# Attention stage: row-maximum units dealt unevenly over the key steps, and each sum of probabilities issued right behind a product group

**Profile.** One profiled execution on the slowest core, in us unless ns is written; L12 is line 12 of the kernel. 1 busy time (PEld: TensorE's weight loads), 2 busy tenths in 40 slices (PEclk: granted clock), 3 DMA queues, 4 the chain that ended last, 5 costly groups with the idle time before them and its releaser, 6 DMA issues. The chain is left out here.

```text
span 4118.9 us, 62117 instructions
## 1 busy us (share of the span) xinstructions
PE 3733.3 (91%) x17724; PEld 2220.5 (54%) x17724; DVE 2366.2 (57%) x4632; ACT 1540.5 (37%) x2628; POOL 1978.2 (48%) x977
## 2 busy tenths in 40 slices
PE   6889999499699999999999999999996659999998
PEld 3677777377444444444434444444432448888887
DVE  3344534344498787777777777778851852222222
ACT  2111111122016565555656555656665111111111
POOL 1343443343216666565656666666665543333333
PEclk8899999799769999999999999999998889999999
DMA  6432231445620222211222212222001951000000
GB/s 228 130 113 70 70 108 46 147 169 196 181 61 12 58 58 61 58 39 28 60 58 58 61 23 45 60 58 58 12 9 58 317 179 42 31 31 31 31 31 31
DMA packets 178959, 320.84 MB, mean 78 GB/s; under 512 B 53795, under 2 KB 70339, under 8 KB 168775
## 3 DMA queue, kind: packets, MB, share of 16 engines
q1 hardware_dynamic: 170437, 311.39, 26.3%
q10 hardware_dynamic: 8256, 6.29, 0.6%
HBM read 219.44 MB, written 103.95 MB: 79 GB/s over the span
## 5 line engine op out<-in xcount | busy, mean ns | idle before, releaser
L1293 POOL TENSOR_TENSOR probs<-probs 128x1024 f32<-128x1024 f32 x512 | 1221.0, 2385 | 868.2 <-ACT probs L1194 868.2
L1194 ACT ACTIVATE probs<-ps 128x512 f32<-128x512 f32 x2048 | 1127.0, 598 | 768.6 <-PE ps L1115 473.2
L1231 DVE TENSOR_REDUCE mx<-ps 128x1 f32<-128x512 f32 x1344 | 886.4, 685 | 183.2 <-PE ps L1109 183.2
L1115 PE MATMUL ps<-q,k 128*128 128x512 f32 x2048 | 898.4, 444 | 39.1 <-ACT probs L1194 29.9
L1109 PE MATMUL ps<-k,q 126*128 126x512 f32 x2048 | 847.3, 427 | 52.2 <-DMA v<-v_d 32.0
L1115 PEld LDWEIGHTS ps<-q,k 128*128 128x128 f32 x2048 | 382.2, 188 | 811.3 <-ACT probs L1194 688.1
L1227 DVE CUSTOM_DVE_ANT_0 trash<-ps,wide 128x512 f32<-128x512 f32 x704 | 475.1, 687 | 157.5 <-PE ps L1109 130.1
L1125 PE MATMUL ps<-probs,v 128*32 128x512 f32 x4096 | 548.9, 608 | 7.3 <-ACT cx L1178 6.8
L1109 PEld LDWEIGHTS ps<-k,q 126*128 126x128 f32 x2048 | 403.8, 197 | 150.4 <-DVE mx L1227 47.6
L1801 POOL TENSOR_TENSOR u_lo<-u,u_hi 128x512 fp32r<-128x512 f32 x128 | 176.0, 1377 | 447.9 <-DVE u_hi L1751 447.9
L1252 DVE TENSOR_TENSOR ps<-ps,wt 128x256 f32<-128x256 f32 (+2 forms) x704 | 306.4, 439 | 138.3 <-PE ps L1115 136.8
(11 more groups left out here) (213 smaller groups left out, 4817.8 us busy)
## 6 DMA issues: line engine op xcount, KB each, us to landing
rb<-ratio_d SPq DMA_DIRECT2D x128, 128.0 KB, 4.4
q<-q_hi_d SPq DMA_DIRECT2D x32, 512.0 KB, 8.2
k<-k_hi_d SPq DMA_DIRECT2D x32, 512.0 KB, 10.7
ctx_t_d<-cx SPq DMA_DIRECT2D x128, 128.0 KB, 2.3
x<-x_d SPq DMA_DIRECT2D x16, 1024.0 KB, 5.6
xk<-in_x_t SPq DMA_DIRECT2D x8, 1024.0 KB, 11.4
xt<-in_x_chunks SPq DMA_DIRECT2D x8, 1024.0 KB, 7.9
y<-in_x_tiles SPq DMA_DIRECT2D x8, 1024.0 KB, 5.5
```

What stands on the lines that cost most here:

```text
L1115: pe.matmul(st(u, t, a), k[:, u, a, kt * P:(kt + 1) * P], q[:, u, a, qc * CH:(qc + 1) * CH], start=True, stop=True).then_inc(st_mm, 1)
L1194: act.activation(pe_ring[:, t % RING, a, :], st(u, t, a), ACT.Exp).then_inc(exp_done, 1)
L1231: dve.tensor_reduce(out, s1(u, e), AX.X, ALU.max).then_inc(unit_max, 1)
L1293: pool.tensor_tensor(pp[:, d % ADDED, :, :], pe_ring[:, 2 * d % RING, :, :], pe_ring[:, (2 * d + 1) % RING, :, :], ALU.add).then_inc(added, 1)
```

**Timings so far.**

| what | value |
|---|---|
| time, median of three | 4124.98 us |
| the profiled execution's own time | 4120.69 us |
| its span | 4118.9 us |
| busy over the span: PE, DVE, ACT, POOL | 3733.3, 2366.2, 1540.5, 1978.2 us |
| busy from 2000 to 2300 us: PE, DVE, ACT, POOL | 290.88, 234.67, 179.26, 184.59 us |
| granted clock in that stretch | 0.99 |
| score matmuls (L1115) from 1340 to 2960 us | 1666 |

**Computes.**

```python
scores = jnp.einsum('bqhd,bkhd->bhqk', qh, kh) / np.float32(np.sqrt(hd))
bias = rel_table[_rel_bucket(n)]
scores = scores + jnp.transpose(bias, (2, 0, 1))[None]
attn = jax.nn.softmax(scores, axis=-1)
ctxv = jnp.einsum('bhqk,bkhd->bqhd', attn, vh).reshape(Bb, n, hid)
```

**Modification.** The number of units in a step is no longer two throughout. A step with a band has one, and the 22 units left over are dealt to the 42 other steps, which so have two or three. A unit of a step that has two or more is issued between its two score tiles, the others behind them; a lone unit comes behind both. Of the units of the pair after next, 12 instead of 16 are now computed in the last eight steps. The sum group of four steps moves from step t % 4 == 2 to the end of step t % 4 == 3, right behind the product group of that step, and ScalarE's copy of the finished sums moves one step back.

```diff
+        COUNT = [1 if segment(t) else 2 for t in range(STEP)]
+        plain = [t for t in range(STEP) if not segment(t)]
+        extra = UNITS - sum(COUNT)
+        for i in range(extra):
+            COUNT[plain[i * len(plain) // extra]] += 1
+        LATE = sum(COUNT[STEP - EARLY:])
+        FIRST = [LATE + sum(COUNT[:t]) for t in range(STEP - EARLY)] + [sum(COUNT[STEP - EARLY:t]) for t in range(STEP - EARLY, STEP)]
+
         def units_of(n, u, t):
 
-            ahead, at = (1, t + EARLY) if t < STEP - EARLY else (2, t + EARLY - STEP)
+            ahead = 1 if t < STEP - EARLY else 2
             if isinstance(n, int) and n + ahead >= PAIRS:
                 return []
-            return [(n + ahead, (u + ahead) % SETS, PER * at + i) for i in range(PER)]
+            return [(n + ahead, (u + ahead) % SETS, FIRST[t] + i) for i in range(COUNT[t])]
...
                 for t in range(STEP):
                     units = units_of(n, u, t)
-                    for a in range(2):
-                        scores(n, u, t, a)
-                        if units:
-                            unit(*units[a])
+                    between = min(max(len(units) - 1, 0), 1)
+                    scores(n, u, t, 0)
+                    for e in units[:between]:
+                        unit(*e)
+                    scores(n, u, t, 1)
+                    for e in units[between:]:
+                        unit(*e)
                     if t == 1 and begun:
                         product(n - 1, (u - 1) % SETS, DUOS - 1)
-                    if t == 2 and begun:
-                        total(n - 1, QUADS - 1)
                     if t % 2 == 1 and t >= 3:
                         product(n, u, (t - 3) // 2)
-                    if t % 4 == 2 and t >= 6:
-                        total(n, (t - 6) // 4)
+                    if t == 3 and begun:
+                        total(n - 1, QUADS - 1)
+                    if t % 4 == 3 and t >= 7:
+                        total(n, (t - 7) // 4)
...
-            for e in range(PER * EARLY):
+            for e in range(LATE):
                 unit(1, 1, e)
...
-                    if t == 3 and begun:
+                    if t == 4 and begun:
                         take_sums(n - 1, NQC - 1)
...
-                    if t - 1 in TAKE_AT:
-                        take_sums(n, TAKE_AT[t - 1])
+                    if t - 2 in TAKE_AT:
+                        take_sums(n, TAKE_AT[t - 2])
```

More of the change, by code:

```diff
@@ L964, in attention @@
         UNITS = 2 * QB * NCH
-        PER = UNITS // STEP
         EARLY = 8
@@ L1257, in pair @@
                     units = units_of(n, u, t)
[L1258 to L1262, removed]
+                    between = min(max(len(units) - 1, 0), 1)
+                    if segment(t):
+                        add_band(n, u, t, 0)
+                    for e in units[:between]:
+                        unit(*e)
+                    if segment(t):
+                        add_band(n, u, t, 1)
+                    for e in units[between:]:
+                        unit(*e)
                     if units and units[-1][2] == UNITS - 1:
```

**Forecast.** TensorE was taken as the busy engine in attention, 290 of 300 us. Per pair 2.0 + 3.2 + 1.1 - 0.9 - 1.4 = 4.0 us, over 15 pairs 60 us, gave 4065 us, range 4020 to 4110.

**After the run.** Slower: a run takes 2.2% more time than it did.

The changed kernel takes 4213.88 us (median of four runs, 4206.69 to 4214.8) against 4123.52 us before in the same comparison: ratio 1.0217, 95% interval 1.02 to 1.0235. It is 90 us slower.

A forecast was written before the change was run, and what follows sets the result against it.

The forecast's parts named there:

- band stalls: Steps where bands are added, first 56 steps of a pair: TensorE's stalls there fall by about 2 us a pair.
- bursts lost: Five units in two steps, 0.6 us each on VectorE with three banks: 0.1 us in each of fourteen cycles, 1.4 us.
- The moved sums: Per pair: thirteen sums directly behind a product group win 3.2 us; one moved behind the last unit wins 1.1 us.
- A sum behind its product group saves 0.2 to 0.3 us.: On TensorE, each such sum saves one entry and one exit of the 32-column mode; thirteen a pair, 3.2 us.
- strongest way to the other side: Doubled 32-column group empties banks, VectorE idles, denser bursts stall TensorE 0.6 us a cycle, adjacency saves nothing: about 4180 us; slower 0.08.
- - 0.9: Up to the last unit, in step 55: 116 units instead of 112, 4 x 0.24 = 0.9 us more a pair.
- The pair's end has a floor: Last eight steps: TensorE waits 2.60 us, taken for the landing of the maxima's small transfers; only work before counts.
- the sum of step 54: One sum moves behind the last unit into the wait at the pair's end, winning 1.1 us a pair.

**Why the prediction was wrong.**

The forecast was 4065 us, faster with 0.83; the kernel became 2.2% slower, 4213.88 us.

**The main cause of the outcome is the uneven deal of the units.** With it alone the kernel took 4188.62 us against 4117.68 us, 71 of the 90 us. A unit in a band step cost 0.12 us of the end and the same unit in another step 0.33 us: without the 22 units a pair the stretch from the first to the last score took 1917.3 us, with them in the band steps 1956.9 us (325 units more), with them dealt to the other steps 2026.2 us (329 units more). The last two are 69 us apart. (The first of the two differences also has the order in band steps in it, where a lone unit now stands behind both score tiles; no run separates it.) The other 19 us come from moving the sum groups behind the product groups on top of the deal. In the kernel before, the same move saved 4.7 us.

**The step that failed** is the pair of assumptions on what a unit's place is worth. The forecast held the place neutral (22 x 0.24 = 5.3 us of TensorE a pair out of the band steps and the same into the others) and added 2.0 us of band stalls won and 1.4 us of bursts lost. Taking the 22 units out was so to be worth 7.3 us a pair; it was worth 2.5 (124.6 to 122.1 us). Putting them into the other steps was to cost 6.7 us; it cost 7.2 (122.1 to 129.3 us). The moved sums were to win 3.2 and 1.1 us; they won 0.9 us in the kernel before and lost 1.5 us on top of the deal (129.3 to 130.8 us).

**Step by step** (a quad is the time of four key steps, from one sum group to the next; pair times and quads are means of twelve pairs in the profiled executions):

1. *Band stalls fall by about 2 us a pair.* Wrong, and the largest miss that the deal alone shows, 4.8 us a pair. The band steps were seen to take longer, 7.87 against 7.33 us for a quad, and this was put down to too much work in them. The timelines show the latency of a chain instead: score matmul, VectorE's band addition, ScalarE's exponential, and only then is one of the three score banks free. A burst's fourth score tile starts 1.99 us after the first. The units fitted in part into that wait. With four units fewer (0.96 us) and the sums in their old steps, the band quads of the middle fell from 7.77, 7.87 and 7.78 to 7.32, 7.40 and 7.30 us only; with the sums moved too they take 8.01, 8.10 and 8.01 us.

2. *Bursts of units cost perhaps 0.1 us in each of fourteen cycles.* The right mechanism, mis-sized. VectorE reduces a unit in 0.61 us; quads of ten units need 6.1 us of it in what had been 7.3 us. It looks as if it fits, but units arrive in bursts, 0.24 us of TensorE each, and only three banks hold them. With VectorE's reductions cut to half their columns the stretch from first to last score fell by 85.5 us in the changed kernel (2053.9 to 1968.4) and by 27.5 us in the kernel before (1956.9 to 1929.4). So waits on VectorE make 58 of the 97.0 us that the change added, some 0.26 us in each of 14 cycles of 16 pairs, or 3.6 us a pair where the forecast had 1.4. With the deal alone the bursts cost about 1.9 (7.2 less the units' own 5.3 us). With the reductions halved in both, the changed kernel is still 39.0 us slower. No run takes this part apart; as an estimate, the own time of 329 units (0.24 us each, 79.0 us) less the 39.6 us that they freed in band steps is 39.4 us.

3. *A sum behind its product group saves 0.2 to 0.3 us.* Right only where nothing else waits: with the sums moved alone, four of the eight quads without a band fell from 7.33 to 6.98 us, by 0.35, and the others by 0.05 to 0.19. The trace shows what is saved: the sum group starts 0.88 us after the product group, where a group by itself holds the next matmul off for 1.00 us and has an entry of its own. The Trainium skill, "TensorEngine Tiling (Array Packing)", section "Key Properties", says that changing the tiling mode drains TensorE. By that rule two 32-column groups in a row save such a change, and the trace agrees, by up to 0.35 us. But in the band steps the separate sum had divided two bursts of score tiles, and covered the chain's latency: such a quad went from 7.77 to 8.50 us. Net the move was worth 0.9 us a pair, 4111.83 against 4116.56 us. On top of the uneven deal it cost 1.5 us a pair. While the doubled group runs for 1.9 us no unit arrives, and VectorE idles for 1.29 us and cannot catch up afterwards.

   This stall was the forecast's own strongest way to the other side, with 0.6 us a cycle and with nothing saved by the adjacency; the saving of 0.35 us refutes the second half. Its price of 4180 us was not its own sum either: 2.0 + 1.1 - 0.9 - 14 x 0.6 = -6.2 us a pair gives about 4218 us, and that this lies near the measured time is luck, as the stall was 0.26 us a cycle.

4. *The pair's end has a floor set by the landing of the small transfers, so that work moved behind the last unit is free.* The reason is wrong. The kernel before:

```profile
q<-m_lo SPq DMA_DIRECT2D x4, 4.0 KB, 1.8
```

```profile
2062.90 2.49 SPq L1067 DMA_DIRECT2D q<-m_lo  x4
```

```profile
1701.55 0.49 PE L1115 MATMUL ps<-q,k 128*128 128x512 f32 x1 [2.40 <-issue]
```

```profile
2452.28 0.49 PE L1115 MATMUL ps<-q,k 128*128 128x512 f32 x1 [2.55 <-issue]
```

The first line has the four transfers of the low half with 1.8 us to their landing (the last column), the second their issue, over at 2065.4 us. They are there at about 2067 us, ten microseconds before the score that was said to wait for them. The waits of this form stand at 1701.55, 2077.58 and 2452.28 us, some 375 us apart: three in the stage, as many as TensorE's loop of four turns over three pairs each jumps back. What TensorE waits for at that point no row names, and it stays open. Other pairs show no such wait, so the last eight steps count like all others; the quad across the boundary took 9.52 us before and 9.49 us after the change.

The 1.1 us that were booked for the sum of step 54 came nearly true all the same, by luck: the quad that begins there fell from 8.96 to 7.92 us. The wait that it filled was another one. In the kernel before, a unit of step 57 waited 1.38 us for a bank while VectorE turned the maxima into rows; the changed kernel has no such wait of over 0.5 us.

**What to carry to other kernels.**

Before moving work out of the stretch that looks slow, ask whether its engine waits there for a latency: work that lies in such a wait costs less than its time (here 0.12 of 0.24 us), and it costs its full time, and its consumer's, anywhere else (here 0.33 us). A mean load below 1 (6.1 us of VectorE in 7.3 us) says little when only a few banks stand between producer and consumer; lay out arrivals and drains over one cycle, with the longest gap in which nothing arrives. Two groups that share an array mode are worth joining (up to 0.35 us a join here), but not where the second one filled the latency of another chain: test such a move on top of the others, since here it won 0.9 us a pair alone and lost 1.5 us with the deal.

**What the runs showed of the hardware that was not expected.**

After the 2.60 us wait at the start of a pair, the kernel before ran at the lower of TensorE's two clock levels for a while (granted clock 0.50, 1.2 GHz, in the second stretch below, where a product group took 1.91 us in place of 1.06 us), though the first matmuls behind the wait still ran at 0.24 us each. The columns are the stretch and its length, then the busy time of PE, PEld, DVE, ACT and POOL, the granted clock, and DMA:

```profile
2070.00:2074.00 4.00, 4.00 (x28) 1.52 (x24) 4.00 (x11) 2.32 (x4) 1.90 (x1) 1.00 0.01 2
2079.20:2082.20 3.00, 3.00 (x11) 0.70 (x10) 3.00 (x9) 1.74 (x4) 0.00 (x0) 0.50 0.00 0
2083.00:2087.00 4.00, 3.98 (x24) 1.42 (x23) 4.00 (x9) 2.69 (x6) 1.98 (x1) 1.00 0.00 0
```

Such a wait doesn't always bring it, and a shorter one can. Behind the 2.55 us wait at 2452.28 us the granted clock stayed at 1.00, while it fell to 0.50 at the end of waits of 1.74 and 1.64 us for ScalarE (matmuls at 1576.97 and 1952.66 us):

```profile
1952.66 0.80 PE L1115 MATMUL ps<-q,k 128*128 128x512 f32 x1 [1.64 <-ACT probs L1194]
```

```profile
1952.70:1956.00 3.30, 3.30 (x11) 0.99 (x12) 2.83 (x7) 1.79 (x3) 0.26 (x1) 0.50 0.00 0
2452.30:2456.00 3.70, 3.52 (x17) 1.74 (x18) 3.12 (x9) 1.73 (x3) 0.84 (x1) 1.00 0.03 7
```

So the cost of a short wait may show up a little later, in matmuls that themselves wait for nothing; over the whole attention stage the granted clock was 1.00 in the mean before the change and 0.99 after it, so this doesn't explain the outcome.
